# Moving one small silu forward in ScalarE's order of work

### What is the reference?

```python
x = x + layernorm(attention(layernorm(x)))        # chunked causal linear attention plus a memory read
x = x + layernorm(ffn(layernorm(x)))

# ffn, h = hidden_states: 4 heads, 64 keys a side, 1024 experts, top 8
sim = einsum('pbthn,hkpn->pbthk', q, keys)
scores_xy, idx_xy = top_k(sim, 8)
all_scores = sx[..., :, None] + sy[..., None, :]
scores, pk = top_k(all_scores.reshape(b, t, heads, 64), 8)
indices = take_along_axis(all_idx, pk)            # ix * 64 + iy, clamped to the last of the 1024 experts
w = silu(einsum('btd,bthkd->bthk', h, down_embed[indices]) * softmax(scores))
experts_states = einsum('bthk,bthkd->btd', w, up_embed[indices])
dense = silu(h @ W_up.T) @ W_down.T
return dense + experts_states
```

### What was edited?

The silu of `z_last` leaves the part of a step that works on tile `t[10]` and goes into the part for `t[9]`, behind the silu of head 0 and ahead of the silu of head 2. Between its old and its new place lie the silu of head 2 (line 970), the copy of y (974), the copy of the scores (977) and the first hidden silu (862).

```diff
--- before.py
+++ after.py
@@ -860,10 +860,6 @@
                     if t[10] < TILES - 1:
                         act.wait_ge(s_up_0_in_psum, t[10] + 1)
                         nc.scalar.activation(flat(hT[:, t[10] % 3, 0:4, :]), u_ps[0][:, :], ACT.Silu).then_inc(s_hidden_0_ready, 1)
-                    act.wait_ge(s_last_expert_in_ready, t[10] + 1)
-                    act.wait_ge(s_last_down_ready, t[10] + 1)
-                    nc.scalar.activation(z_last[:, :], z_last[:, :], ACT.Silu, scale=last_down[:, t[10] % 2:t[10] % 2 + 1],
-                                         accum_out=w_last[:, t[10] % 2:t[10] % 2 + 1]).then_inc(s_last_expert_weight, 1)
                     act.wait_ge(s_head_3_weighed, t[10] + 1)
                     if t[10] < TILES - 1:
                         wait(act, s_expert_weights_blocks_turned, t[10])
@@ -966,6 +962,10 @@
                     if t[9] == TILES - 1:
                         act.wait_ge(s_head_1_weighed, TILES)
                         nc.scalar.activation(prob[:, 1, :], prob[:, 1, :], ACT.Silu).then_inc(s_head_1_weights_ready, 1)
+                    act.wait_ge(s_last_expert_in_ready, t[9] + 1)
+                    act.wait_ge(s_last_down_ready, t[9] + 1)
+                    nc.scalar.activation(z_last[:, :], z_last[:, :], ACT.Silu, scale=last_down[:, t[9] % 2:t[9] % 2 + 1],
+                                         accum_out=w_last[:, t[9] % 2:t[9] % 2 + 1]).then_inc(s_last_expert_weight, 1)
                     act.wait_ge(s_head_2_weighed, t[9] + 1)
                     nc.scalar.activation(weights(t[9])[:, 2, :], prob[:, 2, :], ACT.Silu).then_inc(s_head_2_weights_ready, 1)
                 if t[12] is not None:
```

### What does the profiler show before the change?

One profiled execution on the slowest core, in us unless ns is written; L12 is line 12 of the kernel. 1 busy time (PEld: TensorE's weight loads), 2 busy tenths in 40 slices (PEclk: granted clock), 3 DMA queues, 4 the chain that ended last, 5 costly groups with the idle time before them and its releaser, 6 DMA issues.

```text
span 2870.1 us, 48065 instructions
## 1 busy us (share of the span) xinstructions
PE 2835.2 (99%) x14724; PEld 2286.8 (80%) x14724; DVE 2435.6 (85%) x6132; ACT 2530.7 (88%) x3618; POOL 1931.6 (67%) x2455
## 2 busy tenths in 40 slices
PE   8899999999999999999999999999999999999998
PEld 6678878878887888788788878887887888788777
DVE  5788888888888888888888888888888888888886
ACT  5788988888889889888898898898889988898997
POOL 3576667667666766676676667666766766676674
PEclk9999999999999999999999999999999999999999
DMA  4566667666766676676667666766766676677664
GB/s 120 136 167 168 166 168 174 164 167 172 171 166 170 168 169 164 169 174 164 167 170 172 165 169 169 167 165 169 173 165 168 170 173 164 170 169 167 151 151 117
DMA packets 450053, 471.58 MB, mean 164 GB/s; under 512 B 234883, under 2 KB 384516, under 8 KB 449796
## 3 DMA queue, kind: packets, MB, share of 16 engines
q0 software_dynamic: 52832, 199.77, 35.6%
q1 hardware_dynamic: 396964, 268.74, 31.6%
HBM read 137.37 MB, written 131.20 MB: 94 GB/s over the span
## 4 chain that ended last, share of the span: by engine, by line
PE 92%; POOL 2%; ACT 2%; DVE 1%; issue 1%; DMA 1%; SPq 0%; POOLq 0%; DVEq 0%; ACTq 0%
PE banks L664 85%; PE banks L805 4%; PE banks L788 2%; POOL sums L520 1%; DMA wexp<-wexp 0%; ACT L965 0%; POOL rstd L506 0%; PE banks L607 0%; POOL wexp L574 0%; PE banks L599 0%; POOL cand_best L561 0%; ACT wexp L965 0%; DVE w_blocks L1086 0%; ACT prob L948 0%; ACT wexp L970 0%
## 5 line engine op out<-in xcount | busy, mean ns | idle before, releaser
L520 POOL TENSOR_TENSOR sums<-scores 128x1024 f32<-128x1024 f32 x512 | 1019.7, 2106 | 3.0 <-ACT scores L977 2.1
L506 POOL TENSOR_TENSOR rstd<-var_eps,minus_half 128x1 f32<-128x1 f32 x512 | 519.6, 1015 | 47.1 <-ACT mix_sq L894 17.8
L664 PEld LDWEIGHTS banks<-xn2T,wupT 128*128 128x128 f32 x4096 | 483.9, 188 | 8.1 <-DVE state L1147 1.7
L664 PE MATMUL banks<-deT,xn2T 128*128 128x512 f32 x1024 | 484.7, 596 | 2.5 <-DVE picked L1033 2.5
L664 PE MATMUL banks<-xn2T,wupT 128*128 128x128 f32 x4096 | 485.9, 274 | 1.3 <-DVE state L1147 1.3
L664 PE MATMUL banks<-ue,gT 128*128 128x256 f32 x2048 | 462.9, 379 | 1.5 <-ACT gT L926 0.8
L664 PE MATMUL banks<-wdownT,hT 128*128 128x256 f32 x2048 | 462.9, 379 | 0.0
L554 POOL TENSOR_TENSOR wexp<-wexp,w_last 128x1 f32<-128x1 f32 x127 | 24.1, 190 | 610.8 <-ACT z_last L865 610.8
L664 PEld LDWEIGHTS banks<-wdownT,hT 128*128 128x128 f32 x2048 | 389.1, 190 | 56.8 <-issue 2.6
L664 PEld LDWEIGHTS banks<-ue,gT 128*128 128x128 f32 x2048 | 388.7, 190 | 54.0 <-ACT gT L926 1.2
L664 PEld LDWEIGHTS banks<-deT,xn2T 128*128 128x128 f32 x1024 | 192.1, 197 | 131.5 <-issue 121.8
(11 more groups left out here) (155 smaller groups left out, 6690.0 us busy)
## 6 DMA issues: line engine op xcount, KB each, us to landing
wexp<-wexp POOLq DMA_DIRECT2D x127, 1024.0 KB, 8.9
wexp<-wexp POOLq DMA_DIRECT2D x127, 512.0 KB, 4.6
w_way<-w_blocks SPq DMA_DIRECT2D x127, 512.0 KB, 2.6
g_parts<-w_way SPq DMA_DIRECT2D x508, 128.0 KB, 2.9
xn_way<-xn_blocks SPq DMA_DIRECT2D x248, 128.0 KB, 1.8
x_in<-_attn_hidden_states_dram SPq DMA_DIRECT2D x128, 128.0 KB, 2.5
out_dram<-x_out SPq DMA_DIRECT2D x128, 128.0 KB, 1.8
xn1T<-xn_way SPq DMA_DIRECT2D x500, 32.0 KB, 2.4
```

What stands on the lines that cost most here:

```text
L506: return nc.gpsimd.tensor_tensor(rstd[:, n, m:m + 1], var_eps[:, n, m:m + 1], minus_half[:, :], ALU.pow)
L520: return nc.gpsimd.tensor_tensor(sums[:, k, :, :], scores[:, k, 0:XIN].unsqueeze(2).broadcast_to([P, XIN, NKEYS]), scores[:, HEADS + k, :] ...
L664: last = nc.tensor.matmul(out, lhs(c), rhs(c), start=(start and c == 0), stop=(stop and c == chunks - 1))
```

### How fast was the old version?

| | |
|---|---|
| time, median of 3 | 2871.99 us (2870.59 to 2873.08) |
| the profiled execution's own time | 2871.8 us |
| span of the profiled execution | 2870.1 us |
| granted TensorE clock, share of full speed | 0.997 |
| PE busy | 2835.2 us, 99% |
| ACT busy | 2530.7 us, 88% |
| DVE busy | 2435.6 us, 85% |
| POOL busy | 1931.6 us, 67% |
| chain that ended last, by engine | PE 92%, POOL 2%, ACT 2%, DVE 1% |

### What was expected?

TensorE was taken to set the pace. Steady stretch 0, filling at most +1.5 us and draining about -1.5 us summed to 0, so 2872 us, range 2868 to 2876 us.

### Faster or slower?

New time over old: 0.997, so close to no change.

The changed kernel takes 2863.65 us (median of 10 runs, 2859.99 to 2865.44) against 2871.66 us (10 runs, 2870.56 to 2873.12) of the kernel before: 8.0 us less, a ratio of 0.997 with a 95% interval of 0.9962 to 0.9979. The profiled execution took 2865.44 us, with a span of 2863.7 us. It is the slowest of its ten, so the two traces differ by 6.4 us only.

What follows compares the result with a forecast made beforehand.

Steps and rivals of the forecast that it cites:

- unless it removes a wait of TensorE, and there is none to remove: Between 600 and 2400 us TensorE waited only 0.3 us, so ACT or GpSimd gains there become their idle time.
- In the steady stretch the sum is therefore 0: Steps of about 22 us between 600 and 2400 us: no net change; only filling and draining can move.
- The strongest way to slower: Later scores delay DVE's maxima and TensorE's mask: 0.1 us in 128 steps, about 2885 us; slower by over 0.2%: 0.07.
- they would still come in time: Scores copy ends near 1412.5 instead of 1412.01; DVE's first maximum starts at 1412.95, leaving some 0.4 us.
- GpSimd's gain: Scores copy releases the key sums at about 1412.6 instead of 1413.16: half a microsecond gained on GpSimd.
- can only become more idle time: Anything ACT or GpSimd gain in the steady stretch becomes their own idle time, unless a TensorE wait goes.
- No new table load, head 3's silu not delayed: On ACT, silus surround both places, so no table load; head 3's silu waits for transposed weights until 1413.11 anyway.
- Filling and draining: First hidden silu up to 0.5 us later in three waits, at most +1.5 us; earlier key sums at end, about -1.5 us.

### Why was the prediction wrong?

It said no change, 2872 us within 2868 to 2876 us; measured were 2863.65 us against 2871.66 us.

**The main cause.** TensorE waited in the steady steps for the causally masked scores that DVE makes (the mask, for short) and that TensorE loads as weights, about 0.056 us a step on average. Taken from the starts of the matmul groups, beyond their least distances, this sums to 5.3 us over 95 steps before and 0.7 us after. DVE was late because it followed GpSimd, and GpSimd was late because it idled until ACT had done the silu of the last expert. With only GpSimd's order changed, so that its key sums no longer stand behind that silu, the kernel took 2862.79 us; with the change made but GpSimd held back to its old moment, 2871.69 us; with only the mask moved forward past 0.4 us of DVE's work, 2864.26 us. Of the 8.0 us, the traces show 4.4 in those 95 steps and 3.0 at the end, where about half is the same wait for the mask.

**The step that failed: "unless it removes a wait of TensorE, and there is none to remove".** It rested on the list of waits, which gives 0.3 us for 1800 us. That list counts idle time between matmul records, and the ends of matmuls are modelled. Here the matmul whose weights came late was recorded as longer, and as overlapping less with the one before, with hardly any idle time ahead of it. The wait was readable elsewhere in the same trace: the mask's product had a mean of 397 ns where others of its shape had 380, and the queue of weight loads was idle 11.5 us ahead of it. The Trainium skill warns of this in Perfetto Trace Analysis, Identifying the Most-Contended Engine: TensorE's share of matmul time doesn't tell how close it is to its limit; the page names the busy share of the weight loads, beside the share of peak FLOPs, as the better measure. This case agrees with the first half: matmul time was 99% of the span before and after, while 8 us went. The busy share of the weight loads was 80% in both and didn't show the wait either; the idle time ahead of one load did. With that step "In the steady stretch the sum is therefore 0" falls too. The 95 steps between the mask products of tiles 20 and 115 took 4.4 us less.

**The link seen with the wrong sign.** The strongest way to slower was a mask held up by the later scores copy. The link from DVE's mask to TensorE was the right one, but the mask was already late before the change. The scores, 0.33 us later (their copy ends at 12.60 instead of 12.27 us after a step's first up product), held up nothing: DVE's first maximum comes 0.6 us behind them, at 13.21 us. That they would still come in time was right. The same sentence should have asked what an earlier mask would give.

**GpSimd's gain** was put at 0.5 us; the key sums of head 0 start 0.75 us earlier, in part because the scores copy came only 0.33 us later and not 0.5. That they are then released by the scores copy was right: GpSimd waits 0.5 us a step for it. That this "can only become more idle time" was wrong, since DVE was waiting for GpSimd (43.0 us from 600 to 2400 us ahead of its work on head 1's key sums in line 1152, now 3.0) and TensorE, hidden, for DVE.

**No new table load, head 3's silu not delayed:** right. The table loads number 512 in both traces, and the silu of head 3 starts 0.12 us earlier in the step, since the transpose that it waits for ends earlier.

**Filling and draining.** The waits of TensorE for the first hidden silu were to rise from 6.9 us by at most 1.5; they rose to 8.0, and are 8.0 or 6.9 us in all seven traces according to whether the first steps have the silu in its new place. The end was to give back about 1.5 us; with the new place for the last ten tiles alone the kernel took 1.9 us less (ratio 0.9992, interval 0.9983 to 1.0001, so not settled by the time), and in the traces the last stretch is 3.0 us shorter with the change. Both had the right sign; the second was forecast at half of what the traces show, and of its 3.0 us about half is the hidden wait for the mask, which the forecast didn't have. What shortens the rest, behind the last mask product, isn't tested by itself.

### What carries over to other kernels?

An engine that is 99% busy with hardly a wait listed may still be held up in more than half of its steps (51 of 82 here). Compare the mean duration of a matmul group with others of its shape, and look at the idle time ahead of its weight load; 17 ns too many on one group were the sign of 5.3 us in 95 steps here. The surest measure was the distance from the start of one matmul group to the start of the next, against its least value. Before an engine "off the path" is dismissed, follow the one that waits for it until a chain ends at the bottleneck with real slack, and count the slack in ns.

### What did the runs show that was not expected?

**A tiny add stretched sixfold.** GpSimd's add of 128x1 took 190 ns before; in the changed kernel it takes 1083 ns on average from 600 to 2400 us. In one steady step of its trace it starts at 1562.54, 0.17 us into DVE's multiply of line 1078 (1562.37 to 1563.61), and ends at 1563.66, 0.05 us behind it. So it goes in 119 of 127 steps; in the other eight the add starts no later than the multiply, or at its very end or behind it, and takes 0.19 us. In a kernel that differs from before only in that GpSimd does the add behind the key sums, it took 192 ns. It costs nothing, since GpSimd has then still 0.5 us to wait for the scores; it adds 108 us to POOL's busy time (24.1 to 131.8), which grew by 121 us in all. The Trainium skill says in SBUF — State Buffer, Who interferes with whom, that a DVE instruction with two inputs in SBUF (here `picked` and `prob`) contends with a GpSimd instruction that reads SBUF, and that the ports they share work as an exclusive lock. This trace agrees, with those two ends 0.05 us apart.

**The clock in the first steps spreads the times.** The ten runs of the changed kernel lie 5.5 us apart, the ten of before 2.6. The mean granted clock of the changed kernel's runs goes with the time: 0.996 in the slowest (2865.44 us), 0.998 in the fastest (2859.99 us). While the pipeline fills and TensorE still waits (116 us busy of the first 140 before the change), the granted clock falls to 1.2 GHz three or four times, for 3.4 or 6.8 us each, and returns to 2.4. How often this happens differed from trace to trace, 10 to 20 us in all before 140 us. The stretch from 0 to 200 us, before and then after (third column from the end: granted clock):

```profile
0.00:200.00 200.00, 174.49 (x907) 137.15 (x908) 142.78 (x381) 145.22 (x217) 109.75 (x157) 0.97 0.56 139
```

```profile
0.00:200.00 200.00, 176.43 (x898) 137.76 (x899) 141.45 (x378) 143.89 (x215) 110.36 (x156) 0.95 0.55 138
```

A difference of 1 or 2 us between single traces of such a kernel can therefore be the clock of its first steps and not the change.
